# Merging the opening block into the first attention block, and closing the last expert layer on TensorE by quarters

### What is the reference?

```python
# layer 0 attention: softmax over the 16 heads of one token, not over tokens
qkv = (x @ w_qkv + b_qkv).reshape(B, L, 16, 3 * 64);  q, k, v = split(qkv)
k = k + pos_enc
attn = softmax(einsum('blhd,blgd->blhg', q, k) / 8)
out = einsum('blhg,blgd->blhd', attn, v).reshape(B, L, 1024) @ w_out + b_out
# layer 0 ffn: soft mixture of 16 experts x 64 slots
se = (layernorm(slot_embeds) * slot_g + slot_b) * scale
logits = einsum('bnd,esd->bnes', layernorm(x, norm_g, norm_b), se)    # dispatch, experts, combine
...
# layer 1 attention: low-rank keys and values, rotary, distance bias, memory term
...
# layer 1 ffn: 8 experts of width 352, the best 2 of each token
combine[t, sel] = top_w / sum(top_w)
y = einsum('tef,efd->ted', silu(x @ w_gate) * (x @ w_up), w_down)
x = layernorm(x + einsum('ted,te->td', y, combine))
```

### What was edited?

`preamble` is gone. Its loads, turns and copies stand inside `attention0`'s program: x is turned and the first columns copied, and the projections of unit 0 begin; the other columns, the position term (now by quarters and all on VectorE), the slot norm and x plus bias are placed between the copies of units 0 and 1, and the turns of the slots between the projections of unit 1. The projections wait for their own quarter of the weights. The slot norm's gain, shift and scale are applied once, as the turned slots are copied out. From unit 2 on, the copy of the first keys (`k_in`) stands ahead of the VectorE turn of the unit before the last.

In `experts1` ScalarE spreads every token's two shares onto diagonals during the expert loop (32 copies of the identity, each row scaled). After the scatters SyncE reads back four of the eight parts and ScalarE's queue the other four. TensorE then adds up each tile of rows as two matmuls with the diagonals and one of x with the identity, in PSUM; every quarter of the tiles gets its own statistics, norm and store, and block n5 is gone.

```diff
 def attention0, tensor:
-                pe.wait_ge(s_w, 16 * 12)
-                pe.wait_ge(s_apart, 1)
+                turn_x(pe)
+                turn_job(pe, 0)
                 for u in range(NU + 2):
                     for k in range(12):
                         if cur:
                             project(pe, u, k)
+                        if u == 0 and k in (1, 2, 5, 7, 9):
+                            turn_job(pe, (1, 2, 5, 7, 9).index(k) + 1)
+                        if u == 1 and k in (9, 10):
+                            turn_slots(pe, k - 9)
...
 def attention0, project:
+            if u == 0 and c == 0:
+                pe.wait_ge(s_w[k // 3], 16 * 3)
+            if f == 0:
+                pe.wait_ge(s_c, B)
...
 def attention0, vector:
+                for b in range(B):
+                    x_in(v, b)
+                job_in(v, 0)
                 for u in range(NU + 2):
+                    if u < 2:
+                        key_rows(v, u, 0)
                     if cur:
                         q_in(v, u, 0)
+                        k_in(v, u, 0)
                     if two:
                         turn(v, u - 2, 1)
                     if cur:
-                        k_in(v, u, 0)
                         for g in (1, 2):
+                            if u < 2:
+                                key_rows(v, u, g)
                             q_in(v, u, g)
+                            if u == 0:
+                                job_in(v, 2 * g - 1)
                             k_in(v, u, g)
+                            if u == 0:
+                                job_in(v, 2 * g)
+                    if u < 2:
+                        key_rows(v, u, 3)
...
                         k_in(v, u, 3)
+                    if u == 0:
+                        job_in(v, 5)
+                        v.wait_ge(s_f, 32)
+                        slots.state(ST)
+                        slots.vector(v)
+                        x_plus_bias(v)
+                    if u == 1:
+                        slots_in(v, 0)
+                        slots_in(v, 1)
...
 def attention0, new:
+        def slots_in(v, b):
...
+            nc.vector.tensor_scalar(seT[:, b * T:(b + 1) * T], XT[2 + b], slot_gs[:, 0:1], slot_gs[:, 1:2],
+                                    ALU.mult, ALU.add).then_inc(s_sc, 1)
...
 def experts1, scalar:
+                    if 4 <= i < TK * NT + 4:
+                        spread(a, i - 4)
...
+                nc.scalar.activation(warm[:, 0:1], epsc[:, 0:1], ACT.Sqrt)
+                for k in range(2):
+                    a.wait_ge(s_sc[k], 16 * len(range(k, NS, 2)))
+                for q in range(B):
+                    read_back(a, 1, q)
+                for q in range(B):
+                    at = slice(q * NB, (q + 1) * NB)
+                    a.wait_ge(s_mv, (q + 1) * NB)
+                    nc.scalar.activation(std[:, at], mv[:, at, 1], ACT.Sqrt, bias=epsc[:, 0:1]).then_inc(s_std, 1)
+                    a.wait_ge(s_of, q + 1)
+                    for t in range(NB // 2, NB):
+                        g = q * NB + t
+                        last = nc.scalar.activation(x_nat[:, g, :], total_of(g), ACT.Identity, bias=off[:, g:g + 1],
+                                                    scale=rstd[:, g:g + 1])
+                    last.then_inc(s_na, 1)
...
 def experts1, tensor:
+                pe.wait_ge(s_wg, TK * NT)
+                for q in range(B):
+                    pe.wait_ge(s_yr[q], 16 * TK)
+                    for t in range(NB):
+                        g = q * NB + t
+                        for k in range(TK):
+                            nc.tensor.matmul(total_of(g), weigh[:, k, g, :], y01[:, k, g, :], start=(k == 0), stop=False)
+                        last = nc.tensor.matmul(total_of(g), ident[:, :], x_nat[:, g, :], start=False, stop=True)
+                    last.then_inc(s_sum, 1)
...
 def build:
-        norm_rows(nc, "n5", sems, norm0, out=out)
```

More of the change, by code:

```diff
@@ L331, in norm_twice @@
         sems[n].done(count)
[L335 to L434, removed]
@@ L443, with attention0 @@
 APART = -2.0 ** 100
-def attention0(nc, x_nat, xT, ident, w, bias, wo, posb, apart, norm, s_w, s_wo, s_apart):
-    with Phase(nc, "a0") as ph:
+def attention0(nc, a, x_nat, xT, ident, ones, epsc, jobs, sc, se, seT, slot_gb, w, bias, posT, posb, wo, bo, apart, small, norm,
+               s_1, held):
+    with Phase(nc, "a0", held) as ph:
+        rows_in = [ph.sb(f"rows{k}", [P, P]) for k in range(len(jobs))]
+        apart32, slot_gs = ph.sb("apart32", [P, T + 2 * H0]), ph.sb("slot_gs", [P, 2])
         Q, K = ph.sb("q", [P, 2, P // 2, H0, 2]), ph.sb("k", [P, 2, H0, P])
@@ L464, in attention0 @@
         VY = ph.ps("vturned_y", [P, 2, T])
+        s_id, s_xi, s_rows, s_f, s_t, s_c, s_ct, s_cc, s_set, s_z32, s_pb, s_st, s_sc, s_pos, s_bo, s_xb, s_gs, s_wo, s_apart = (
+            ph.sem(n) for n in ("ident_in", "x_in", "rows_in_", "slots_in", "x_turned", "xT_in", "columns_", "columns_out", "set",
+                                "apart32_in", "posb_", "slots_turned", "slots_out", "positions", "bias_in", "x_and_bias",
+                                "slot_scaled", "w_out_in", "apart_"))
+        s_w = [ph.sem(f"w_qkv_in{g}") for g in range(4)]
+        slots = Norm(nc, ph, {n: Counted(ph.sem(f"se_{n}")) for n in (
+            "stats", "mean_var", "std", "rstd", "off", "normed_v", "normed_a")}, se, se, ST, epsc)
         s_pj, s_qk, s_v, s_S, s_mx, s_sub, s_e, s_sm, s_rc, s_n, s_tr = (ph.sem(n) for n in (
@@ L468, in attention0, with turn_x @@
             "vturned_", "vrows_in", "pv", "o_out", "y_", "x", "zeros"))
+        XT = [SC[0][:, :, :].rearrange("p n c -> p (n c)"), SC[1][:, :, :].rearrange("p n c -> p (n c)"),
+              OB[0][:, :, :].rearrange("p n c -> p (n c)"), OB[1][:, :, :].rearrange("p n c -> p (n c)")]
         rows = [slice(half * HD0, (half + 1) * HD0) for half in range(2)]
         quad = [slice(32 * j, 32 * j + 32) for j in range(4)]
+        def turn_x(pe):
+            pe.wait_ge(s_id, 16)
+            pe.wait_ge(s_xi, 16 * B)
+            for b in range(B):
+                for n in range(NB):
+                    last = nc.tensor.transpose(XT[b][:, n * P:(n + 1) * P], x_nat[:, b * NB + n, :], ident[:, :])
+                last.then_inc(s_t, 1)
@@ new lines, in turn_job, with turn_slots @@
+        def turn_job(pe, k):
+            parts, r, n, dst = jobs[k]
+            if k == 0:
+                pe.wait_ge(s_rows, 16 * sum(len(j[0]) for j in jobs))
+            wait(pe, s_cc, k - 1)
+            nc.tensor.transpose(VY[0:n, k % 2, 0:r], rows_in[k][0:r, 0:n], ident[0:r, 0:r]).then_inc(s_ct, 1)
+        def turn_slots(pe, b):
+            slots.ready(pe, b)
+            pe.wait_ge(s_c, B)
+            for n in range(NB):
+                last = nc.tensor.transpose(XT[2 + b][:, n * P:(n + 1) * P], se[:, b * NB + n, :], ident[:, :])
+            last.then_inc(s_st, 1)
@@ new lines, in x_in, with job_in, key_rows @@
+        def x_in(v, b):
+            v.wait_ge(s_t, b + 1)
+            nc.vector.tensor_copy(xT[:, b * T:(b + 1) * T], XT[b]).then_inc(s_c, 1)
+        def job_in(v, k):
+            parts, r, n, dst = jobs[k]
+            v.wait_ge(s_ct, k + 1)
+            nc.vector.tensor_copy(dst[0:n, 0:r], VY[0:n, k % 2, 0:r]).then_inc(s_cc, 1)
+        def key_rows(v, k, g):
+            if k == 0 and g == 0:
+                v.wait_ge(s_cc, 1)
+                v.wait_ge(s_pos, 16)
+            at, wide = slice(4 * g, 4 * g + 4), [P, 4, P]
+            nc.vector.tensor_tensor(posb[:, k, at, :], posT[:, k:k + 1, :].broadcast_to(wide),
+                                    bias[:, H0 + 4 * g:H0 + 4 * g + 4].unsqueeze(2).broadcast_to(wide), ALU.add).then_inc(s_pb, 1)
@@ L513, in turn_v @@
                 wait(pe, s_x, u - 1)
+            if u == 0 and q == 0:
+                pe.wait_ge(s_cc, len(jobs))
             for i in range(4):
@@ L523, in pv @@
             wait(pe, s_ot, 2 * (2 * u + c))
+            if u == 0 and c == 0:
+                pe.wait_ge(s_sc, 2)
             for i in range(8):
@@ L573, in q_in @@
             v.wait_ge(s_pj, 12 * u + 3 * g + 1)
+            if u == 0 and g == 0:
+                v.wait_ge(s_cc, 1)
             if g == 0:
@@ L593, in add, with exps, v_in @@
                 norm.aggregate(v, 2 * u - 2)
-        def exps(a, u, half):
-            a.wait_ge(s_sub, 2 * u + half + 1)
+        def exps(act, u, half):
+            act.wait_ge(s_sub, 2 * u + half + 1)
             nc.scalar.activation(PR[:, half, :, :], PR[:, half, :, :], ACT.Exp, scale=HD0 ** -0.5).then_inc(s_e, 1)
-        def v_in(a, u, g):
-            a.wait_ge(s_pj, 12 * u + 3 * g + 3)
-            wait(a, s_vt, 4 * (u - 1))
+        def v_in(act, u, g):
+            act.wait_ge(s_pj, 12 * u + 3 * g + 3)
+            wait(act, s_vt, 4 * (u - 1))
+            if u == 0 and g == 0:
+                act.wait_ge(s_cc, 1)
             for j in range(4):
```

(100 more changed lines are left out.)

109 lines of the change are left out of this document (68 added, 41 removed).

### What does the profiler show before the change?

One profiled execution on the slowest core, in us unless ns is written; L12 is line 12 of the kernel. 1 busy time (PEld: TensorE's weight loads), 2 busy tenths in 40 slices (PEclk: granted clock), 3 DMA queues, 4 the chain that ended last, 5 costly groups with the idle time before them and its releaser, 6 DMA issues. The chain is left out here.

```text
span 945.4 us, 24902 instructions
## 1 busy us (share of the span) xinstructions
PE 791.8 (84%) x10210; PEld 542.9 (57%) x10210; DVE 569.8 (60%) x1283; ACT 434.5 (46%) x836; POOL 190.2 (20%) x213
## 2 busy tenths in 40 slices
PE   1789999997599999899777999999999952799950
PEld 1668887775457777799356333433434342577730
DVE  5466665656356645687366978888887227343426
ACT  0243443442367742344457166666666741233313
POOL 1000000001045560000242000000000002577731
PEclk8799999998689999899779589999999965899985
DMA  8000000000030014000200000000000006111122
GB/s 208 18 3 3 3 3 4 3 3 3 2 112 1 1 59 141 2 2 1 68 0 2 6 3 4 2 3 3 2 3 3 2 22 207 37 48 49 49 73 80
DMA packets 40661, 29.34 MB, mean 31 GB/s; under 512 B 11176, under 2 KB 38926, under 8 KB 40330
## 3 DMA queue, kind: packets, MB, share of 16 engines
q1 hardware_dynamic: 34800, 22.05, 8.4%
q0 software_dynamic: 2496, 4.66, 1.9%
q10 hardware_dynamic: 3258, 1.09, 0.5%
HBM read 23.32 MB, written 4.65 MB: 30 GB/s over the span
## 5 line engine op out<-in xcount | busy, mean ns | idle before, releaser
L1408 DVE TENSOR_REDUCE a_negmax<-a_rowscores 128x1 f32<-128x512 f32 x256 | 163.4, 684 | 18.6 <-PE a_rowscores L1329 11.5
L1443 ACT ACTIVATE a_probs<-a_scoresT 128x1024 f32<-128x1024 f32 x128 | 130.9, 1023 | 77.4 <-PE a_scoresT L1349 77.4
L487 PE MATMUL a_proj<-xT,w_qkv 128*64 128x128 f32 x1536 | 104.2, 282 | 11.4 <-DVE a_k L584 7.7
L487 PEld LDWEIGHTS a_proj<-xT,w_qkv 128*64 128x64 f32 x1536 | 84.4, 139 | 22.0 <-DVE a_k L584 11.2
L1329 PE MATMUL a_rowscores<-ksT,qsT 24*128 24x512 f32 x256 | 82.1, 533 | 3.7 <-DVE a_negmax L1408 1.2
L1349 PE MATMUL a_scoresT<-bias,fold 96*32 96x512 bf16 x1024 | 80.9, 394 | 0.0
L1366 PE MATMUL a_outT<-a_probs,a_vz 128*32 128x256 f32 (+1 forms) x896 | 75.3, 414 | 0.3 <-ACT a_probs L1443 0.3
L1340 PE MATMUL a_scoresT<-qsT,ksT 26*128 26x512 f32 x256 | 65.7, 509 | 0.0
L605 ACT ACTIVATE a_v<-a_proj,bqkv 128x128 f32<-128x128 f32 x128 | 36.5, 372 | 51.9 <-PE a_proj L487 51.9
L624 POOL TENSOR_TENSOR a_probs<-a_probs,a_rsum 128x512 f32<-128x512 f32 x16 | 16.4, 1047 | 185.3 <-DVE a_rsum L560 185.3
L578 DVE TENSOR_TENSOR a_q<-a_proj,bqkv 128x512 f32<-128x512 f32 x32 | 22.0, 687 | 49.8 <-PE a_proj L487 49.8
(11 more groups left out here) (269 smaller groups left out, 1624.6 us busy)
## 6 DMA issues: line engine op xcount, KB each, us to landing
wg<-in_L_ffn_Wg_dram SPq DMA_DIRECT2D x16, 128.0 KB, 2.1
wu<-in_L_ffn_Wu_dram SPq DMA_DIRECT2D x16, 128.0 KB, 2.2
wd<-in_L_ffn_Wd_dram SPq DMA_DIRECT2D x16, 128.0 KB, 2.3
e_y<-y_rows SPq DMA_DIRECT2D x8, 256.0 KB, 5.0
w_qkv<-in_L_attn_w_qkv_dram SPq DMA_DIRECT2D x12, 128.0 KB, 3.9
bias<-in_att_bias_dram SPq DMA_DIRECT2D x1, 1536.0 KB, 8.8
e_wgu<-in_L_ffn_w_gate_dram SPq DMA_DIRECT2D x8, 176.0 KB, 3.1
e_wgu<-in_L_ffn_w_up_dram SPq DMA_DIRECT2D x8, 176.0 KB, 3.1
```

Source lines behind the costliest of these rows:

```text
L487: last = nc.tensor.matmul(PJ[f % 2][rows[half], j, :], w[:, c, k // 3 * 4 + j, :], xT[:, t0:t0 + P], start=True, stop=True)
L1408: nc.vector.tensor_reduce(neg[:, n % 2, w // 2, h:h + 1], slot("max", i)[:, :], AX.X, ALU.max, negate=True).then_inc(release("max", i), 1)
L1443: nc.scalar.activation(PR[:, J % 3, 2 * p:2 * p + 2, :], S2[U % 2][:, :, :], ACT.Exp).then_inc(s_e, 1)
```

### What were the times without the change?

| | |
|---|---|
| time, median of 3 runs | 949.06 us (946.77 to 950.37) |
| the profiled execution's own time | 947.62 us |
| span of that execution | 945.4 us |
| busy: PE, DVE, ACT, POOL | 791.8, 569.8, 434.5, 190.2 us |
| granted TensorE clock, mean | 0.901 |
| granted clock at 10 to 20, 20 to 30, 40 to 60 us | 0.71, 0.50, 1.00 |
| granted clock at 905 to 915, 915 to 920, 920 to 946 us | 1.00, 0.54, 0.50 |
| DMA share at 0 to 10, 10 to 20, 20 to 30 us | 0.72, 1.00, 0.41 |
| DMA share and rate at 915 to 920, 920 to 925 us | 0.55 at 158 GB/s, 0.98 at 262 GB/s |

### Did it help?

Faster: a run takes 2.5% less time than it did.

The changed kernel took 922.53 us (median of 4 runs, 920.8 to 924.93) where the kernel before took 947.91 us (median of 4, 944.48 to 950.37): the ratio is 0.9753 with a 95% interval of 0.9734 to 0.9771. The medians differ by 25.4 us; by the ratio the gain is 23.4 us (21.7 to 25.2 us). The profiled execution took 924.93 us with a span of 923.1 us (947.62 and 945.4 us before); it has the highest of the four times, so the two traces differ by only 22.3 us.

The account below looks back on a forecast made before the run. TensorE was taken to set the pace in the attention. Gains of 11 us (start), 3 us (keys) and 3 us (end less expert-loop copies) sum to 17 us, so 932 us, range 925 to 939.

Parts of the forecast that it names:

- The keys, 3 us: In the attention, copying keys ahead of the turns cuts the 7.7 us projections waited for keys; 3 us taken.
- The start, 11 us: Attention's opening: merged projections begin at about 12 us, not 30.20 us, removing 18 us; part returns, net about 11 us.
- a stall between units 0 and 1: In the attention, TensorE stalls about 3 us while VectorE does slot norm and x plus bias.
- The end, 4 us less 1 us for the copies in the expert loop: Last norm at 938 us against 942.18 us, gain about 4 us; ScalarE's 32 copies cost about 1 us.
- a matmul of the sums: At the end, 48 TensorE matmuls at 0.28 to 0.31 us each at full clock; the first eight about 4 us.
- The other side: Overloaded VectorE delays units 0 and 1, start gains nothing; low-clock end 8 us later; about 954 us; slower: chance 0.02.

### Why was the prediction right in direction and wrong in size?

The measured outcome has three causes, each run alone on one chip against the kernel before at 944.85 us. Putting VectorE's copy of the first keys ahead of its turns gives 8.2 us (interval 5.0 to 11.1 us), the merged start 7.7 us (5.9 to 11.4 us), and the new end 4.9 us (3.2 to 7.5 us). They sum to 20.8 us; the whole change gave 22.7 and 25.4 us in its two comparisons by the medians, 22.4 and 23.4 us by the ratios. The forecast was 17 us: 11 for the start, 3 for the keys, 3 for the end and the expert loop. The main cause of the miss is that the reordering of one copy per unit, charged at 3 us, is worth about as much as the whole merged start: with it alone the kernel took 936.6 us.

- *The keys, 3 us: this term failed most.* The forecast read that projections waited 7.7 us for keys in the whole attention and took 3 us of it, without a reason in any row for the cut. The mechanism was right and the size was not. With the order changed alone, that wait fell to 0.5 us and the kernel took 936.6 us. A full unit takes 23.9 us in place of 25.1 us. TensorE paces the attention: from 74 to 200 us it was busy for 119.96 us before, and for 125.94 us with this order. Here a wait on it, ended by an engine that had less urgent work in front, was worth its full length; the turns that were put back by 0.69 us were not waited for by as much more (TensorE's wait for turned probabilities, over the whole attention, was 7.3 us before and 7.8 us with this order).
- *The start, 11 us: about 3 us more than the run alone gave, though its interval reaches to 11.4 us.* The forecast took 18 us off for the earlier projections and gave 7 us back, of which 3 us for a stall between units 0 and 1. The first projection was forecast at about 12 us and came at 12.51 us. The stall was 4.27 us, and behind it TensorE ran at 1.2 GHz (granted clock 0.50 from 34 to 38 us); a second wait of 2.18 us followed unit 1, where VectorE copied the slots. With the start alone the lead over the kernel before was 19.8 us at unit 0's scores, 10.0 us by the second unit's row maximum and 9.4 us at the first row of the next stage, so about 10 us came back, and the kernel took 937.16 us. Moving only x plus bias (2.28 us of VectorE) from the seam into a gap of VectorE in unit 1 shortened the stretch from unit 0's scores to its row maximum by 3.0 to 3.4 us, which shows the seam as the place of the loss. The kernel then took 919.34 us, 3 to 4 us below the changed kernel by the ratios, though the intervals overlap.
- *The end, 4 us less 1 us for the copies in the expert loop: too little.* The loop did not become longer: 108.5 us with the copies, 108.4 us without. And a matmul of the sums took 0.223 us and not 0.28 to 0.31 us. The forecast divided the 0.93 us of three matmuls by three, but that length runs to the end of the last of a short group. In the sums a group of three also lasts 0.84 us by its length (907.77 to 908.61 us), yet the next starts 0.67 us after it. So 48 matmuls took 12.4 us (904.27 to 916.65 us) and not 15 us. From the last scatter to the last norm the time fell from 28.5 us to 22.3 us in the changed kernel and to 23.6 us with the end alone. With VectorE in TensorE's place for these sums, and all else of the end kept, it was 24.0 us and the kernel took 923.34 us beside 921.41 us: the matmuls were a small part of the gain. The larger part, 28.5 to 24.0 us, came with the quarters, the merged norm and the read-back over two queues, which no run takes apart.
- *The other side.* The forecast's slow case was that an overloaded VectorE holds TensorE back, that the clock stays low, and that the start gains nothing. VectorE did hold TensorE back and the clock did fall, but only for parts of units 1 and 2, not long enough to use up the start's gain.

So the sum was low: the keys short by about 5 us, the end with its loop by about 2 us, and the start too high by about 3 us, where only the first is well clear of the noise. What the whole gave beyond the three parts, 1.9 to 4.6 us by the medians, lies within the intervals, and no run assigns it. About 1 us more of the distance between 932 and 922.53 us is the kernel before, reckoned at 949.06 us and measured at 947.91 us.

The Trainium skill bears on the rate of the sums: its page "FP8 and Floating Point Precision" (TensorE Precision Notes) counts four passes of the array for a true float32 matmul, and its page "TensorE: Matmul & The Clock Gate" (Wait — 56ns, not 53.3ns?) gives 55.6 ns from start to start of 128 columns at 2.4 GHz and 106.7 ns at 1.2 GHz; an estimate from these pages is 4 x 55.6 = 222 ns and 4 x 106.7 = 427 ns. The trace agrees: 0.223 us a matmul at the full clock (0.67 us for three) and 0.427 us at the low one (1.28 us for three, 905.68 to 906.96 us).

### What carries over to other kernels?

On an engine that runs its program in order, put the operation that the pacing engine waits for next ahead of the ones that it needs later: the waits by releaser name it, and here, where the waiting engine set the pace, the wait counted in full. When an opening block is merged into a pipeline, its work should go into gaps in the middle of units; at a seam between units it made the pacing engine wait here, 4.27 us, and TensorE then also ran at the low clock for a while. For a rate, take the distance from start to start in a stream, not the length of a short group divided by its count.

### What did the runs show of the hardware that was not expected?

The same code ran at the low clock for different lengths in different executions. Three places show it. The lines are of timelines: start, length, engine, line, tiles, count, idle before and releaser.

At the start, TensorE's first 32 records of projections (16 matmuls) in the changed kernel took 3.68 us in its first trace:

```profile
12.51 3.68 PE L453 MATMUL a_proj<-xT,w_qkv 128*64 128x128 f32 x32 [0.61 <-DVE xT L405]
```

In the second trace of the same kernel they took 1.97 us:

```profile
12.42 1.97 PE L453 MATMUL a_proj<-xT,w_qkv 128*64 128x128 f32 x32 [0.60 <-DVE xT L405]
```

From there to unit 0's scores 15.78 us passed in the first trace (12.51 to 28.29 us) and 14.00 us in the second (12.42 to 26.42 us).

After unit 1 TensorE waits for queries a second time. The first trace of the changed kernel has these two projections there:

```profile
59.65 1.09 PE L453 MATMUL a_proj<-xT,w_qkv 128*64 128x128 f32 x16 [2.18 <-DVE a_q L552]
...
62.11 1.98 PE L453 MATMUL a_proj<-xT,w_qkv 128*64 128x128 f32 x16
```

The second trace has the same wait and no slow projection behind it:

```profile
58.15 1.09 PE L453 MATMUL a_proj<-xT,w_qkv 128*64 128x128 f32 x16 [2.18 <-DVE a_q L552]
...
60.06 1.09 PE L453 MATMUL a_proj<-xT,w_qkv 128*64 128x128 f32 x16
```

All five traces with the merged start have this wait, 2.18 or 2.19 us long: the two of the changed kernel, and those with x plus bias moved, with the sums on VectorE and with the merged start alone. The clock fell after it in three and not in two (the second of the changed kernel and the start alone). With the new order of keys, the pass from the first unit's row maximum to the second's took 25.2 to 25.3 us where the clock fell and 23.8 us where it did not.

At the end the same sums after the same wait for the read-back ran at the low clock for six matmuls (two tiles) in both traces of the changed kernel, for four tiles and most of a fifth with x plus bias moved, and for four tiles in the trace of the end alone (its fifth tile starts at 921.85 us, 5.3 us after the first sum). The last of these, from its fourth tile on:

```profile
920.57 1.06 PE L1891 MATMUL e_gate<-e_y,e_weigh 128*128 128x128 f32 x4
921.42 0.63 PE L1892 MATMUL e_gate<-x_nat,ident 128*128 128x128 f32 x2
921.85 0.72 PE L1891 MATMUL e_up<-e_y,e_weigh 128*128 128x128 f32 x4
```

From the last scatter to the last norm these four traces took 22.3, 22.5, 24.0 and 23.6 us. The Trainium skill says in "TensorE: Matmul & The Clock Gate" (What's actually happening) that the number of matmuls at the low clock varies from run to run of the same kernel; these traces agree, with 16 and none at the start of the changed kernel.

The reading of the granted clock has to be held against the lengths of the matmuls in the first microseconds of a trace. From 26 to 30 us the kernel before and the kernel before with only the keys' copy moved run the same eight turns of the slots. The first line of each pair is the busy time of a stretch (its length, then busy us and count of PE, PEld, DVE, ACT and POOL, the granted clock, the DMA share and GB/s), the second the first four turns. The kernel before:

```profile
26.00:30.00 4.00, 2.23 (x8) 1.43 (x8) 3.06 (x5) 0.00 (x0) 0.00 (x0) 0.50 0.27 52
26.04 1.12 PE L412 MATMUL pre_xt<-ident,se 128*128 128x128 f32 x4 [13.11 <-DVE se L171]
```

The kernel before with only the keys' copy moved:

```profile
26.00:30.00 4.00, 2.23 (x8) 1.43 (x8) 3.17 (x6) 0.00 (x0) 0.00 (x0) 1.00 0.28 55
26.15 1.12 PE L412 MATMUL pre_xt<-ident,se 128*128 128x128 f32 x4 [13.02 <-DVE se L171]
```

One reads 0.50 and the other 1.00, yet the turns took 1.12 us in both. The same four turns take 0.66 us in the changed kernel later, at the full clock (49.05 us). The first projection behind them shows it too: VectorE's copy of its queries starts 2.02 us after it in both traces (30.20 and 32.22 us, 30.31 and 32.33 us), and 1.13 us after it in the second trace of the changed kernel (12.42 and 13.55 us). So TensorE ran at its low level in both, and the 1.00 is not the pace of that stretch. The first trace of the changed kernel reads 1.00 in the same way from 10 to 18 us, while its first 32 records took 3.68 us. What no run here shows is why the low clock lasted so differently after equal waits.
